# A two-layer graph attention kernel on eight cores: reordered copies, gathers, second list and branches

**Profile.** One profiled execution on the slowest core, in us unless ns is written; L12 is line 12 of the kernel. 1 busy time (PEld: TensorE's weight loads), 2 busy tenths in 40 slices (PEclk: granted clock), 3 DMA queues, 4 the chain that ended last, 5 costly groups with the idle time before them and its releaser, 6 DMA issues.

```text
span 117.6 us, 2174 instructions; the slowest of 8 cores (114.9 to 117.6 us)
## 1 busy us (share of the span) xinstructions
PE 84.0 (71%) x699; PEld 65.2 (55%) x699; DVE 82.5 (70%) x399; ACT 54.0 (46%) x145; POOL 41.0 (35%) x68
## 2 busy tenths in 40 slices
PE   4998564949775693596979680699999999819300
PEld 2444442738654481574868560488898988715100
DVE  2554699999999667286499499944954967897600
ACT  5052775689884892455153319602154354053000
POOL 6082848330303687002537978100202202221000
PEclk9999999999999999859999998559999999999985
DMA  3998199999999999999987999999993000000030
GB/s 84 168 238 283 53 74 55 76 79 78 96 82 91 102 106 96 64 79 74 79 177 208 87 112 84 77 101 132 86 172 106 7 0 0 0 0 0 0 100 6
DMA packets 3855, 10.33 MB, mean 88 GB/s; under 512 B 583, under 2 KB 1351, under 8 KB 3712
## 3 DMA queue, kind: packets, MB, share of 16 engines
q0 software_dynamic: 2432, 7.46, 62.8%
q1 hardware_dynamic: 1408, 2.69, 8.9%
HBM read 27.79 MB, written 0.26 MB: 239 GB/s over the span
## 4 chain that ended last, share of the span: by engine, by line
DVE 42%; PE 22%; ACT 10%; issue 8%; DMA 6%; another core or an unknown queue 3%; POOL 2%; SPq 1%; POOLq 0%; DVEq 0%; ACTq 0%
PE acc L1283 14%; DMA rows<-in_x 6%; DVE junk L732 5%; DVE stats L691 5%; DVE fg L748 4%; PE acc L1267 3%; DVE flagmax L760 3%; PE acc L1302 3%; ACT arena L619 3%; DVE meanvar L694 3%; DVE gmat L754 2%; ACT arena L547 2%; PE acc L1193 2%; DVE x L884 2%
## 5 line engine op out<-in xcount | busy, mean ns | idle before, releaser
L1283 PE MATMUL acc<-gmat,arena 128*128 128x258 f16 x224 | 29.2, 286 | 6.2 <-ACT arena L570 6.2
L1283 PEld LDWEIGHTS acc<-gmat,arena 128*128 128x128 fp8e4 x224 | 22.2, 102 | 10.4 <-issue 5.6
L570 ACT ACTIVATE arena<-acc 128x1024 uint16<-128x1024 uint16 x10 | 10.0, 1018 | 20.9 <-PE acc L1267 17.4
L1193 PE MATMUL acc<-gmat,arena 128*128 128x259 f16 x128 | 16.7, 288 | 1.5 <-issue 1.4
L1182 PE MATMUL acc<-wl,arena 128*128 128x128 f32 x64 | 9.6, 295 | 9.2 <-ACT arena L533 8.0
L565 ACT ACTIVATE arena<-rows,nbias,rstd 128x128 f32<-128x128 f32 x32 | 13.1, 479 | 5.5 <-DVE nbias L705 5.5
L1193 PEld LDWEIGHTS acc<-gmat,arena 128*128 128x128 fp8e4 x128 | 12.9, 103 | 4.4 <-issue 2.0
L406 POOL TENSOR_TENSOR rstd<-veps,minus_half 128x4 f32<-128x4 f32 x8 | 8.2, 1021 | 19.2 <-DVE veps L696 19.2
L1182 PEld LDWEIGHTS acc<-wl,arena 128*128 128x128 f32 x64 | 8.0, 196 | 12.2 <-ACT arena L533 10.5
L1229 PE MATMUL acc<-ident 128*128 128x512 f32 x22 | 11.4, 672 | 1.6 <-POOL ident L443 1.6
L432 POOL TENSOR_TENSOR rstd<-veps,minus_half 128x2 f32<-128x2 f32 (+2 forms) x5 | 3.7, 746 | 19.2 <-DVE veps L696 19.2
(11 more groups left out here) (165 smaller groups left out, 144.1 us busy)
## 6 DMA issues: line engine op xcount, KB each, us to landing
arena<-in_adj_own_t POOLq DMA_DIRECT2D x3, 512.0 KB, 17.5
rows<-in_x SPq DMA_DIRECT2D x1, 1024.0 KB, 10.4
rows<-in_x SPq DMA_DIRECT2D x2, 256.0 KB, 5.4
rows<-in_x SPq DMA_DIRECT2D x1, 512.0 KB, 8.4
arena<-in_adj_own_t POOLq DMA_DIRECT2D x2, 256.0 KB, 9.5
out<-outb SPq DMA_DIRECT2D x2, 128.0 KB, 1.9
wl<-in_w0ab SPq DMA_DIRECT2D x1, 193.0 KB, 3.5
wl<-in_w1all SPq DMA_DIRECT2D x1, 129.5 KB, 10.3
```

The costliest lines, as they stand in the source:

```text
L570: act.activation(turned_words[:, s, h, :], pTurnWords[h], ACT.Copy, scale=8.0).then_inc(copied[h], 1)
L1193: mm = pe.matmul(acc[:, OWN_BANK + t, 0:2 * E1 + 1], mask_own[:, jb, t * P:(t + 1) * P], gmat0[:, jb, 0:2 * E1 + 1], start=(jb == 0), stop ...
L1283: mm = pe.matmul(acc[:, bank, 0:2 * E1], turned_f8[:, s, k, :, parity], gmat0[:, jb, 0:2 * E1], start=(jb == 0), stop=(jb == JB - 1))
```

**Timings so far.**

| what | before |
|---|---|
| time, median of 3 runs | 120.37 us (118.99 to 120.96) |
| profiled execution: its own time, and its span | 119.31 us, 117.6 us |
| spans of the eight cores | 114.9 to 117.6 us |
| busy: PE, DVE, ACT, POOL | 84.0, 82.5, 54.0, 41.0 us |
| DMA: read from HBM | 27.79 MB, 239 GB/s over the span |

**Computes.**

```python
h = relu(layernorm(x))
t = tanh(h @ W + b);  e = (t @ a)[:, 0];  valid = sum(t, 1) != 0
x = x + softmax_over(adj > 0 & valid, e) @ (h @ W)            # layer 0
h = relu(layernorm(x))
u = (h @ W1.T + b1) @ w + bw;  v = (h @ W2.T) @ w
p = softmax(where(adj > 0, u[:, None] + v[None, :], -9e15)) @ h
x = x + 0.5 * (p if the row has a neighbour else h) + 0.5 * h  # layer 1
```

**Change tried.** It reorders five things. (1) GpSimd issues the first own-mask loads when x of unit 1 has landed, and ahead of the rsqrt of unit 1. (2) The count and list of the second part move ahead of the last unit's weights and sum, with their PSUM columns in the other bank. (3) The row gathers of the second list come ahead of the slot-x gathers of the first. (4) Copies of turned halves move within and between ScalarE and VectorE, and layer 1's group 2 goes behind the first sum of tile 6. (5) The register loads for the branch move up, the wait for the output goes inside the branch on all engines but SyncE, and three matmuls with unused results before the last layer-1 group go.

```diff
-OWN_AFTER = 2
+OWN_AFTER = 1
-LAYER1_AFTER = {3: (0,), 4: (1,), 5: (2,)}
+LAYER1_AFTER = {3: (0,), 4: (1,)}
-CLOCK_LAST = 3
...
 # GpSimd
             norm_x(0)
             count_constants()
-            norm_x(1)
             pool.wait_ge(x_landed[OWN_AFTER], 16)
             load_own(0)
             load_own(1)
+            norm_x(1)
...
             for k in range(A_TILES):
                 gather_rows(k)
-            for k in range(A_TILES):
-                gather_slot(k)
...
             gather_rows(3)
+            gather_rows(4)
+            gather_slot(0)
+            gather_slot(1)
+            norm_rows(0)
+            gather_rows(5)
+            gather_slot(2)
             gather_slot(3)
-            gather_rows(4)
-            gather_rows(5)
-            norm_rows(0)
             gather_slot(4)
-            for h in range(2):
-                gather_half(SPLIT, h)
+            gather_half(SPLIT, 0)
+            make_lo1(0)
             gather_slot(5)
+            gather_half(SPLIT, 1)
             gather_slot(6)
...
 # every engine but SyncE
             general_on = is_general(pool)
-            quick_done(pool)
             with pool.If(general_on > 0):
+                quick_done(pool)
...
 # ScalarE
+            copy_half(2, 0)
             make_exp1(0)
+            copy_half(2, 1)
             scale_masks(0, (0, 1))
             make_hi1(0)
-            scale_masks(0, (2, 3))
-            for h in range(2):
-                copy_half(2, h)
+            scale_masks(0, (2,))
+            copy_half(3, 1)
+            scale_masks(0, (3,))
             act.wait_ge(u_ready, 1)
             act.activation(rho[:, 0, :], ushift[:], ACT.Exp).then_inc(rho_ready, 1)
-            copy_half(3, 1)
             copy_half(4, 1)
...
-            copy_half(6, 0)
+            copy_half(SPLIT, 0)
+            copy_half(SPLIT, 1)
...
 # VectorE, in the loop over units
+                if b == UNITS - 1:
+                    count(1, B_FB)
                 weigh(b)
...
+            reach_slots(1, B_FB)
             make_lo(UNITS - 1)
-            count(1, B_FB)
-            reach_slots(1, B_FB)
             list_slots(1, B_FB)
...
             weigh1(0)
+            collect_slots(1)
+            own_dots()
+            copy_half(3, 0)
             own_shift()
-            collect_slots(1)
+            collect_slots(2)
+            copy_half(4, 0)
             look_at_bounds()
+            add_rows(1)
+            collect_slots(3)
+            score(1)
+            weigh1(1)
             own_ratio()
-            copy_half(3, 0)
-            collect_slots(2)
-            add_rows(1)
-            copy_half(4, 0)
-            score(1)
-            collect_slots(3)
-            weigh1(1)
+            collect_slots(4)
             copy_half(5, 0)
             add_rows(2)
-            collect_slots(4)
             score(2)
             weigh1(2)
-            copy_half(6, 1)
             collect_slots(5)
...
             score(LAST)
+            general_on = is_general(dve)
             weigh1(LAST)
...
 # TensorE
             count_first(1, B_FB)
+            make_list(1, B_FB)
             sum_own(UNITS - 1)
-            make_list(1, B_FB)
             turn_half(0, 0)
             turn_half(0, 1)
-            for s in range(ST):
-                for h in range(2):
-                    if s == ST - 1 and h == 1:
-                        sum_risk()
-                    sum_half(s, h)
-                    if s + 1 < ST:
-                        turn_half(s + 1, h)
+            for s in range(ST - 1):
+                sum_half(s, 0)
+                turn_half(s + 1, 0)
+                sum_half(s, 1)
+                if s + 1 < SPLIT:
+                    turn_half(s + 1, 1)
                 for group in LAYER1_AFTER.get(s, ()):
                     layer1(group)
+            sum_half(SPLIT, 0)
+            turn_half(SPLIT, 1)
+            layer1(2)
+            sum_risk()
+            sum_half(SPLIT, 1)
             layer1(LAST - 1)
-            keep_clock(0, CLOCK_LAST)
+            general_on = is_general(pe)
             layer1(LAST).then_inc(layer1_summed, 1)
```

More of the change, by code:

```diff
@@ L237, in gat2_kernel @@
         pI = [acc[:, PI_BANK + n, :] for n in range(2)]
-        pFirst = [acc[:, n, c:c + 2] for n, c in ((LIST_BANK, 0), (PI_BANK + 1, LIST_B))]
-        pSteps = [acc[:, n, c + 8:c + 8 + B_FB] for n, c in ((LIST_BANK, 0), (PI_BANK + 1, LIST_B))]
+        pFirst = [acc[:, n, c:c + 2] for n, c in ((LIST_BANK, 0), (PI_BANK, LIST_B))]
+        pSteps = [acc[:, n, c + 8:c + 8 + B_FB] for n, c in ((LIST_BANK, 0), (PI_BANK, LIST_B))]
         pListA = acc[:, LIST_BANK, 64:64 + A_TILES * (A_FB + 1)].rearrange("p (s j) -> p s j", j=A_FB + 1)
-        pListB = acc[:, PI_BANK + 1, LIST_B + 64:LIST_B + 64 + B_TILES * (B_FB + 1)].rearrange("p (s j) -> p s j",
-                                                                                        j=B_FB + 1)
+        pListB = acc[:, PI_BANK, LIST_B + 64:LIST_B + 64 + B_TILES * (B_FB + 1)].rearrange("p (s j) -> p s j",
+                                                                                    j=B_FB + 1)
         pUV = acc[:, LIST_BANK, 255:255 + 2 * D + 1]
@@ L506, in _ @@
             gather_rows(3)
+            gather_rows(4)
[4 more added lines that the diff above has]
+            gather_slot(2)
             gather_slot(3)
-            gather_rows(4)
-            gather_rows(5)
-            norm_rows(0)
             gather_slot(4)
-            for h in range(2):
-                gather_half(SPLIT, h)
+            gather_half(SPLIT, 0)
+            make_lo1(0)
             gather_slot(5)
+            gather_half(SPLIT, 1)
             gather_slot(6)
-            for group in range(LAST):
+            norm_rows(1)
+            for group in range(1, LAST):
                 make_lo1(group)
@@ L652, in _ @@
             general_on = is_general(act)
-            quick_done(act)
             with act.If(general_on > 0):
+                quick_done(act)
                 for layer in range(2):
@@ L864, in collect_slots @@
                 dve.wait_ge(slot_summed, s + 1)
-                dve.tensor_reduce(sums[:, OT + s:OT + s + 1, :], both(SLOT_BANK + s % 2, 1), AX_X,
+                dve.tensor_reduce(sums[:, OT + s:OT + s + 1, :], both(SLOT_BANK + (s + 1) % 2, 1), AX_X,
                                   ALU.add).then_inc(slot_collected, 1)
@@ L947, in own_part, with own_dots @@
                                                   in1=x1[:, t, :], op0=ALU.mult, op1=ALU.add))
-            def own_shift():
+            def own_dots():
                 for t in range(OT):
@@ L952, in own_shift @@
                                                   ALU.add, udot[:, 0, t:t + 1]))
+            def own_shift():
                 settle()
@@ L1133, in g_link @@
                 dve.wait_ge(g_step, g_steps[0])
-            general_on = is_general(dve)
-            quick_done(dve)
             with dve.If(general_on > 0):
+                quick_done(dve)
                 dve.memset(g_none, 0.0).then_inc(g_adj_free, 1)
@@ L1210, in count_first @@
                     pe.wait_ge(uv_ready, 1)
+                else:
+                    pe.wait_ge(fg_ready, UNITS - 1)
                 total = rowtot[:, part:part + 1]
@@ L1270, in sum_half @@
             def sum_half(s, h):
-                bank = SLOT_BANK + s % 2
+                bank = SLOT_BANK + (s + 1) % 2
                 if h == 0 and s >= 2:
@@ L1276, in sum_half @@
                 elif h == 0:
-                    pe.wait_ge(fg_ready, UNITS - 1)
+                    pe.wait_ge(fg_ready, UNITS)
                 pe.wait_ge(copied[h], s + 1)
@@ L1308, in _ @@
             count_first(1, B_FB)
+            make_list(1, B_FB)
             sum_own(UNITS - 1)
-            make_list(1, B_FB)
             turn_half(0, 0)
             turn_half(0, 1)
-            for s in range(ST):
-                for h in range(2):
-                    if s == ST - 1 and h == 1:
-                        sum_risk()
-                    sum_half(s, h)
-                    if s + 1 < ST:
-                        turn_half(s + 1, h)
+            for s in range(ST - 1):
[4 more added lines that the diff above has]
+                    turn_half(s + 1, 1)
                 for group in LAYER1_AFTER.get(s, ()):
                     layer1(group)
+            sum_half(SPLIT, 0)
[3 more added lines that the diff above has]
+            sum_half(SPLIT, 1)
             layer1(LAST - 1)
-            keep_clock(0, CLOCK_LAST)
+            general_on = is_general(pe)
             layer1(LAST).then_inc(layer1_summed, 1)
-            general_on = is_general(pe)
-            quick_done(pe)
             with pe.If(general_on > 0):
+                quick_done(pe)
                 pe.wait_ge(g_spread, 2)
```

**After the run.** New time over old: 0.9674, so faster.

| what | before | after |
|---|---|---|
| time, median | 120.62 us (4 runs, 118.99 to 120.96) | 116.0 us (4 runs, 115.67 to 116.3) |
| ratio after / before | | 0.9674, 95% interval 0.9566 to 0.9781 |
| span of the profiled execution | 117.6 us (core 1) | 113.2 us (core 6) |
| spans of the eight cores | 114.9 to 117.6 us | 107.5 to 113.2 us |
| last output row of VectorE, slowest core | 111.51 us | 110.60 us |

The kernel is faster by 3.3%, about 4 us. In some executions of every kernel here the cores of one die run longer at a lower granted clock; the medians are of all runs, the ratios, their intervals and the spans of the mean core of the others alone. These are lines of the page after: the span, the strip, and the shares of the chain that ended last.

A forecast was written before the change was run, and what follows sets the result against it. From 60 us a ring of engines was taken to bound the kernel, with DMA full until about 91 us. 6.6 - 0.3 + 0.7 + 1.0 - 1.5 - 0.4 = 6.1 us, so 114.2 us from 120.37, between 111 and 117.5.

The forecast's parts named there:

- Branches taken before the output lands: At the kernel's end, after VectorE's last work at 111.51 us with the span at 117.6: about 1 us gained.
- the wait, 4.5 us: TensorE idle 4.56 us before 74.53, for ScalarE's copies of slot tile 2 behind group 0's exponential and scalings; 4.5 us removed.
- 2.1 us of slow sums: TensorE's next sums after that wait take 3.60 and 2.39 us against 1.94 undisturbed; 2.1 us removed.
- VectorE becomes the next limit: VectorE, busy 33 us of the 44 from 60 to 104 us, becomes the next limit; perhaps 1.5 us given back.
- The row gathers of the second list land too late: Counter-case: faster TensorE waits for these rows, its clock falls; with register loads in VectorE's last stretch, 121.5 us; no separate chance.
- The second list's gathers: The second list leaves TensorE ahead of a 1.94 us sum, so its gathers start about 1.7 us sooner; off the chain.
- The first slot sum: On TensorE, behind the second list that now goes first: starts perhaps 0.3 us later, counted as a loss.
- VectorE's last copy: At the end, VectorE's copy of the last half, 0.69 us, goes to ScalarE; counted as 0.7 us gained.
- The early masks: First masks, issued at 11.94 behind a 1.0 us power, fill two microseconds of nearly idle DMA; not on the chain.
- The dropped matmuls: Matmuls that kept the clock up are dropped; this may cost 0.4 us.

**Why the size was off, and where the gain comes from.**

The main cause of the measured gain is the tail, the stretch from VectorE's last output row to the end of the span. Where TensorE, VectorE, ScalarE and GpSimd wait for the output inside the branch that isn't entered, and no longer ahead of it, the span ends 2.6 us behind VectorE's last output row on the slowest core and not 6.1 us. With that wait alone put back ahead of the branch the changed kernel took 120.34 us, ratio 1.0003 (0.9939 to 1.0066) to the kernel before; with it alone moved, the kernel before took 117.75 us, ratio 0.9816 (0.9766 to 0.9866). The parts don't add up to the whole: the tail is 2.2 to 2.6 us by itself and 4.3 us when it is taken out of the changed kernel, and ScalarE's new order, taken out of it, is 2.9 us. The span of the mean core shows both sides: 116.0 us before, 114.6 us with all but the tail, 113.3 us with the tail alone, 110.5 us with both.

In what follows a slot tile is 128 of the listed nodes: TensorE turns its gathered rows in two halves, ScalarE or VectorE copies each half, and TensorE sums over the copy in 16 matmuls. VectorE finishes the tiles in groups.

- The forecast was a gain of 6.1 us to 114.2 us (120.37 less 6.1 is 114.3); measured were some 4 us, to 116.0 us, inside the range of 111 to 117.5 us. That it came out near is partly luck: two terms missed in opposite directions.
- "Branches taken before the output lands give about 1 us." This term was mis-sized: the tail shrank by 3.5 us (6.1 to 2.6 us) in the two traces, and putting it back cost 4.3 us (116.0 to 120.34 us). The trace before had 6.1 us between VectorE's last row and the end of the span, of which a transfer of 1.9 us is the output; the 4.2 us left were there to be asked about. In the trace before no instruction packet moved from 103 to 111.5 us, and then packets moved at 114 to 115 us and up to 117.6 us, behind the output; after the change they move while the engines wait. That the fetch behind a branch is what took the time is read from these packets and wasn't isolated. The Trainium skill (Runtime: NRT & Kernel Launch, Instruction fetch mechanics) has it that a taken branch to a target outside the two pages held must fetch that page by DMA before it goes on, and the packets agree with it. The Trainium skill (Advanced Engine Details and Errata, Control Flow Timing) gives about 108 ns for a compare-and-branch itself; 3.5 us is far more than that, and no run here timed a branch alone.
- "I take away the wait, 4.5 us, and 2.1 us of slow sums, 6.6 us together." The wait did go: ScalarE's copies of tile 2 no longer stand behind the exponential of group 0. The step that failed is that its whole length, and that of the sums at the lower clock, was taken off the end. With ScalarE's order alone put back the kernel took 118.93 us, so the order is worth 2.9 us in the changed kernel. TensorE ran ahead into what came next: 2.3 to 2.9 us on six of eight cores for the copy of the first half of slot tile 6, which the same change put behind the exponential and scalings of group 2, and up to 2.3 us at a time for gathered rows. With that copy moved ahead of group 2 the median was 115.22 us, 0.8 us less. In its profiled execution, the fastest of four (113.06 us), the last output row came 2.4 us sooner on the mean core (108.10 to 105.69 us), and two cores needed 45 us from the first slot sum to the last output row where all had needed 50 to 52 us before: on those cores the forecast's size is there.
- The kernel's time is its slowest core's, and there the last output row of VectorE came only 0.9 us sooner (111.51 to 110.60 us). On cores 5 to 7 ScalarE idled 3.6 to 5.0 us for a turned half of slot tile 2, up to 71.6 us; on core 6, the slowest, the records of that turn had ended 4 us before. Before the change such an idle time of 3.2 to 3.6 us lay on cores 0 to 3. On core 6 the sum right behind took 3.60 us, at a granted clock of 0.53, as the sum behind the old wait did (3.60 us at 0.50), so the same cost was paid there for another reason. Late rows aren't that reason on core 6, since the first half of the same tile had been copied at 65.33 us; why the turns are seen late is open.
- "VectorE becomes the next limit and gives perhaps 1.5 us back." Not borne out where it was tried: with 2.3 us of reductions taken out of VectorE at 80 us the kernel took 116.56 us, ratio 0.9645 (0.9576 to 0.9714), against 0.9674 for the changed kernel. Something was given back, but the waits in the trace are for ScalarE's copy and the late turns.
- "The row gathers of the second list land too late", the strongest way to the other side: true of some cores, and not decisive. With half rows for two tiles TensorE's waits of a microsecond and more for them vanished, and the time was 115.88 us, the same within the intervals. The second list's gathers, forecast to start 1.7 us sooner, did so by 2.4 us on the mean core (59.6 to 57.1 us), yet the last one landed 0.9 us later (90.4 to 91.3 us), with the DMA strip full until then.
- The first slot sum was to start 0.3 us later. It starts at 57.1 to 58.5 us on the eight cores, where it was 57.4 to 60.0 us, so this small term had the wrong sign. The 0.7 us for VectorE's last copy was not tried by itself.
- The early masks were held to be off the chain. With the masks put back the kernel took 117.55 us, ratio 0.9785 (0.972 to 0.9849) against 0.9674 (0.9566 to 0.9781); this may be 1.3 us of the gain, and isn't settled. The DMA time gained at 12 us stood idle again at 37 to 42 us, until the first list was made.
- The dropped matmuls cost the 0.4 us that was forecast, read from the two traces: the last group's sums took 1.03 us on the slowest core, behind a wait of 3.61 us, against 0.62 us on the slowest core before. No run put them back.

**What to carry to other kernels.**

Put the distance from the last arithmetic to the end of the span in a row of its own: what is left when the output transfer is taken off is waiting and branching, and here a wait that stood ahead of a branch on four engines was worth as much as the reorder of the middle, or more. When a change takes away a long wait of one engine, walk that engine on to the next releaser in the new order, above all one that the change itself has put later. And on eight cores make the sum for the slowest core: here two cores gained 2.6 and 4.4 us from the first slot sum to the last output row, and the time of the kernel took nothing from them.

**What was not expected of the hardware.**

- The end of this program was not set by its data: 4.5 us passed between the output's last packet and the end of the span before, with packets of instructions among them, and 0.8 us after, with the same output.
- TensorE's recorded end can be far from the moment when its result is seen: the turn whose records end at 67.5 us released ScalarE at 71.56 us, with VectorE at 71.78 us and the next sum at nearly half speed (3.60 us against 1.94 us). It struck cores of one die alone in each of nine profiles, the first in some and the second in others, in the kernels of before and after alike, and on the four cores of that die the landings of the row gathers of tiles 2 and 3 are missing from the trace as well.
- Halving 4 MB of the row reads (2.1 MB of 27.79 MB left out) removed every wait of TensorE for them of over 1 us and gave no gain in time that these runs can measure (115.88 against 116.0 us).
